# Expert rows gathered by slot lists built on TensorE, in place of a scatter into expert order

**Profile.** How to read it: one execution, slowest core, us unless ns; L and a number is a source line. 1 busy time by engine, 2 the same in 40 slices (tenths; PEclk the granted TensorE clock), 3 DMA queues, 4 the chain that set the end, 5 groups by cost and what they waited for, 6 DMA issues and landing times.

```text
span 2061.9 us, 34069 instructions
## 1 busy us (share of the span) xinstructions
PE 1301.8 (63%) x10601; PEld 852.2 (41%) x10602; DVE 1045.1 (51%) x2359; ACT 642.5 (31%) x1132; POOL 526.5 (26%) x584
## 2 busy tenths in 40 slices
PE   1566367777756565008999933888887401999891
PEld 0444245445434445005555511555554400555550
DVE  5777455666636773522222255767674442222225
ACT  1222034444443221003333310555555100333330
POOL 1334111111103340472222212212210065222220
PEclk9877578989988875559999975999999555999995
DMA  8500021121200000011111156333231011111114
GB/s 235 66 0 0 16 48 33 36 44 31 38 11 0 0 0 0 30 53 32 34 36 36 35 133 103 55 52 60 45 62 23 0 40 48 35 35 36 35 36 131
DMA packets 194423, 89.80 MB, mean 44 GB/s; under 512 B 128939, under 2 KB 186676, under 8 KB 194356
## 3 DMA queue, kind: packets, MB, share of 16 engines
q1 hardware_dynamic: 185652, 71.02, 17.0%
q0 software_dynamic: 8704, 17.91, 2.4%
HBM read 28.96 MB, written 30.03 MB: 29 GB/s over the span
## 4 chain that ended last, share of the span: by engine, by line
PE 42%; DVE 11%; issue 9%; POOL 9%; DMA 7%; SPq 6%; ACT 1%; DVEq 1%; POOLq 0%; ACTq 0%
PE PS L913 13%; PE PS L939 7%; POOL slots L1127 5%; DMA qT<-qs 5%; SPq L811 4%; PE PS L580 3%; PE PS L929 3%; PE PS L501 2%; PE PS L549 2%; PE PS L307 2%; PE PS L565 2%; SPq L1282 1%; POOL ks L767 1%; PE PS L537 1%; PE PS L878 1%
## 5 line engine op out<-in xcount | busy, mean ns | idle before, releaser
L913 PE MATMUL PS<-wgu,xTs 128*128 x584 | 306.3, 608 | 25.7 <-issue 24.6
L639 ACT ACTIVATE pt<-PS 128x768 f32<-128x768 f32 (+1 forms) x256 | 234.2, 918 | 257.5 <-PE PS L501 256.2
L1020 DVE TENSOR_TENSOR pt<-pt,PS 128x512 f32<-128x512 f32 x146 | 100.5, 688 | 338.6 <-PE PS L913 305.6
L1132 POOL DMA_INDIRECT outs<-ys,xs x144 | 137.9, 957 | 418.3 <-DVE ys L1028 412.1
L720 DVE TENSOR_REDUCE m<-PS 128x4 f32<-128x1024 f32 x128 | 156.2, 1224 | 95.2 <-PE PS L501 93.9
L720 DVE TENSOR_REDUCE sg<-PS 128x6 f32<-128x768 f32 x128 | 122.1, 955 | 128.8 <-PE PS L501 127.5
L501 PE MATMUL PS<-tables 64*128 64x192 bf16 (+2 forms) x2048 | 184.6, 260 | 0.0
L965 ACT ACTIVATE pt<-PS 128x512 f32<-128x512 f32 x146 | 87.2, 597 | 294.7 <-PE PS L913 294.7
L939 PE MATMUL PS<-wdn,pt 128*128 x1152 | 163.5, 285 | 21.4 <-issue 19.6
L1127 POOL DMA_INDIRECT slots<-xr,ix x128 | 122.8, 960 | 209.8 <-DVE ix L1011 188.5
L939 PEld LDWEIGHTS PS<-wdn,pt 128*128 128x128 f32 x1152 | 139.4, 191 | 79.7 <-issue 79.6
(11 more groups left out here) (196 smaller groups left out, 2298.5 us busy)
## 6 DMA issues: line engine op xcount, KB each, us to landing
slots<-empty SPq DMA_DIRECT2D x38, 258.0 KB, 9.9
xs<-slots SPq DMA_DIRECT2D x152, 64.5 KB, 1.8
pt<-outs SPq DMA_DIRECT2D x16, 512.0 KB, 4.2
outs<-ys,xs POOLq DMA_INDIRECT x144, 2.2
wgu<-in_L_ffn_w_gate SPq DMA_DIRECT2D x1, 2048.0 KB
wgu<-in_L_ffn_w_up SPq DMA_DIRECT2D x1, 2048.0 KB
wdn<-in_L_ffn_w_down SPq DMA_DIRECT2D x8, 256.0 KB
qT<-hqT SPq DMA_DIRECT2D x128, 4.0 KB
```

What stands on the lines that cost most here:

```text
L639: s.activation(k.pt[:, a % 4, :, 0:w], k.PS[:, self.bank:self.bank + 2, 0:w], ACT.Exp, scale=self.scale).then_inc(self.s_p, 1)
L913: t.matmul(k.PS[:, 1 + 2 * p + w, :], k.xTs[:, p, :], k.wgu[:, w, ds(e, 1), :].squeeze(1), start=True, stop=True).then_inc((self.s_gate_ps ...
L1020: v.tensor_tensor(k.hs[:, p, :], k.sgs[:, p, :], k.PS[:, 2 + 2 * p, :], ALU.mult).then_inc(self.s_h, 1)
L1132: g.indirect_dma_start(k.outs, bass.IndirectOffsetOnAxis(ap=k.xs[:, u, D:D + 1].bitcast(I32), axis=0), k.ys[:, u, :], None).then_inc(self. ...
```

**Timings so far.**

| | us |
|---|---|
| time, median of 3 | 2061.23 (2059.76 to 2064.73) |
| profiled execution, its own time | 2063.71 |
| its span in the trace | 2061.9, granted TensorE clock 0.822 |
| run 0: router part, first transposes to the first operation of the routing | 794.2 to 825.1 |
| run 0: routing on VectorE | 825.1 to 843.9 |
| run 0: scatter, first indirect DMA to the first transpose of a slot tile | 845.7 to 930.0 |
| run 1: the same stretch, roughly | 1665 to 1745 |
| run 0: 72 slot tiles, roughly | 930 to 1206 |

**Task.**

```python
def _L1_ffn_ref(x, router_w, w_gate, w_up, w_down):        # 8 experts, top 2, D = 128, D_FF = 512
    xf = x.reshape(-1, D)
    logits = xf @ router_w.T
    scores = jax.nn.softmax(logits, axis=-1)
    topk_scores, topk_ids = jax.lax.top_k(scores, TOP_K)
    topk_scores = topk_scores / topk_scores.sum(-1, keepdims=True)
    cw = (jax.nn.one_hot(topk_ids, N_EXPERTS, dtype=xf.dtype) * topk_scores[..., None]).sum(1)
    def body(acc, inputs):
        wg, wu, wd, w = inputs
        h = jax.nn.silu(xf @ wg) * (xf @ wu)
        acc = acc + w[:, None] * (h @ wd)
        return (acc, None)
    out, _ = jax.lax.scan(body, jnp.zeros_like(xf), (w_gate, w_up, w_down, cw.T))
    return out.reshape(Bx, Tx, D)
...
x = x + 0.5 * _L0_ffn_ref(_layernorm(x, axis=-1), ...)
x = x + _L0_attn_ref(_layernorm(x, axis=-1), ...)
x = x + 0.5 * _L0_ffn_ref(_layernorm(x, axis=-1), ...)
x = x + 0.5 * _L1_ffn_ref(_layernorm(x, axis=-1), ...)     # expert stage, run 0
x = x + _L1_attn_ref(_layernorm(x, axis=-1), ...)
x = x + 0.5 * _L1_ffn_ref(_layernorm(x, axis=-1), ...)     # expert stage, run 1
```

**Change tried.** The normalised rows of all 32 tiles are kept in SBUF (in buffers of the attention) and stored once to DRAM in token order, by SyncE, as the groups come. The router loop is unrolled, with four PSUM banks for the transposes and one bank that collects all logits; the copies of the logits are gone. After the routing, the slot of each pair is split into a tile number and a position within the tile. VectorE forms two one-hot tables for four token tiles at once: one over the 128 positions, one over the 76 slot tiles, the latter multiplied by the token's tile number and by its number within the tile. TensorE multiplies the tables, 64 matmuls that add up in one PSUM bank, which gives for every slot the number of its row. VectorE makes two integer lists out of it. GpSimd then gathers each slot tile with one indirect DMA by the list, four tiles ahead of the computation, and scatters the outputs by the other list; per slot tile it issues two indirect DMAs instead of one. The scatters of the input rows, SyncE's loads of slot tiles and both overwritings of the slots with empties are gone; unused slots read two tiles of padding rows that are stored once.

```diff
     def tensor(self, eng):
         k, t = self.k, self.k.nc.tensor
-        def transposes(g, u):
+
+        def transposes(g):
             eng.wait_ge(self.s_xn, g + 1)
+            if g >= 4:
+                eng.wait_ge(self.s_xnT, g - 3)
             for j in range(GT):
-                last = t.transpose(k.PS[:, u, j * P:(j + 1) * P], k.xn4[:, u, j, :], k.ident[:, :])
+                last = t.transpose(k.PS[:, g % 4, j * P:(j + 1) * P], k.xng[g][:, j, :], k.ident[:, :])
             last.then_inc(self.s_xnT_ps, 1)
 
-        def logits(g, u):
+        def logits(g):
             eng.wait_ge(self.s_xnT, g + 1)
-            eng.wait_ge(self.s_top, g - 1 + CR)
             for j in range(GT):
-                last = t.matmul(k.PS[:, 2 + u, j * NE:(j + 1) * NE], k.xnTg[:, u, j * P:(j + 1) * P], k.rw[:, :],
+                o = (g * GT + j) * NE
+                last = t.matmul(k.PS[:, 4, o:o + NE], k.xnTg[g % 4][:, j * P:(j + 1) * P], k.rw[:, :],
                                 start=True, stop=True)
             last.then_inc(self.s_lg_ps, 1)
-        transposes(0, 0)
-        with eng.Fori(0, NG // 2 - 1) as m:
-            for u in range(2):
-                transposes(2 * m + u + 1, 1 - u)
-                logits(2 * m + u, u)
-        transposes(NG - 1, 1)
-        logits(NG - 2, 0)
-        logits(NG - 1, 1)
+        transposes(0)
+        transposes(1)
+        for g in range(NG):
+            if g + 2 < NG:
+                transposes(g + 2)
+            logits(g)
 
         eng.wait_ge(self.s_mask, 1)
-        t.matmul(k.PS[:, 2, 0:NT * NE], k.before[:, :], k.chosen[:, :], start=True, stop=True)
-        t.matmul(k.PS[:, 3, 0:NT * NE], k.onesb[:, :], k.chosen[:, :], start=True, stop=True).then_inc(self.s_rank_ps, 1)
+        t.matmul(k.PS[:, 5, 0:NT * NE], k.before[:, :], k.chosen[:, :], start=True, stop=True)
+        t.matmul(k.PS[:, 6, 0:NT * NE], k.onesb[:, :], k.chosen[:, :], start=True, stop=True).then_inc(self.s_rank_ps, 1)
+        for g in range(NG):
+            eng.wait_ge(self.s_hot, g + 1)
+            for i in range(2 * GT):
+                last = t.matmul(k.PS[:, 7, 0:2 * NL], k.hotb[:, g % 2, i, :], k.hota[:, g % 2, i, :],
+                                start=g + i == 0, stop=g == NG - 1 and i == 2 * GT - 1, skip_group_check=True)
+            last.then_inc(self.s_list_ps, 1)
...
-        for s, n in ((self.s_top, CR), (self.s_h, CR), (self.s_y, CR)):
+        for s, n in ((self.s_h, CR), (self.s_y, CR)):
             eng.sem_inc(s, n)
-        def tokens(g, u):
+        for g in range(NG):
             for j in range(GT):
-                last = normalise(k, g * GT + j, k.xn4[:, u, j, :])
+                last = normalise(k, g * GT + j, k.xng[g][:, j, :])
             last.then_inc(self.s_xn, 1)
-
-        def copied(g, u):
-            eng.wait_ge(self.s_lg_ps, g + 1)
-            v.tensor_copy(k.lg[:, ds(g * GT, GT), :],
-                          k.PS[:, 2 + u, 0:GT * NE].rearrange("p (a b) -> p a b", b=NE)).then_inc(self.s_top, 1)
-        tokens(0, 0)
-        tokens(1, 1)
-        with eng.Fori(0, NG // 2 - 1) as m:
+        eng.wait_ge(self.s_lg_ps, NG)
+        self.route(eng, ch)
+
+        def hot(g, u):
+            if not isinstance(g, int):
+                eng.wait_ge(self.s_list_ps, g - 1)
+            at, n = ds(g * GT, GT), [P, 2, GT, NL]
+            a, b = k.qa[:, :, at], k.qb[:, :, at]
+            hotb = k.hotb[:, u, :, :].rearrange("p (r j) c -> p r j c", r=2)
+            hota = k.hota[:, u, :, :].rearrange("p (r j) c -> p r j c", r=2)
+            iota = k.iotab[:, :].unsqueeze(1).unsqueeze(1)
+            part = k.lists[:, P + NL:P + NL + 2].unsqueeze(2).unsqueeze(3).broadcast_to(n)
+            tile = k.lists[:, ds(g * GT + 2, GT)].unsqueeze(1).unsqueeze(3).broadcast_to(n)
+            ch.run(v.tensor_tensor(hota[:, :, :, 0:NL], iota[:, :, :, 0:NL].broadcast_to(n),
+                                   a.unsqueeze(3).broadcast_to(n), ALU.is_equal))
+            v.tensor_tensor(hotb, iota.broadcast_to([P, 2, GT, P]), b.unsqueeze(3).broadcast_to([P, 2, GT, P]), ALU.is_equal)
+            ch.run(v.tensor_tensor(hota[:, :, :, NL:2 * NL], hota[:, :, :, 0:NL], part, ALU.mult))
+            v.tensor_tensor(hota[:, :, :, 0:NL], hota[:, :, :, 0:NL], tile, ALU.mult).then_inc(self.s_hot, 1)
+        hot(0, 0)
+        hot(1, 1)
+        with eng.Fori(1, NG // 2) as m:
+            ch.enter(m - 1, 4)
             for u in range(2):
-                copied(2 * m + u, u)
-                tokens(2 * m + u + 2, u)
-        copied(NG - 2, 0)
-        copied(NG - 1, 1)
-        eng.wait_ge(self.s_top, NG + CR)
-        self.route(eng, ch)
-
-        def rows(m):
-            for u in range(RING):
-                t = RING * m + u
-                if not isinstance(m, int):
-                    eng.wait_ge(self.s_sc[u], self.sc0 + 32 * m)
-                for r in range(2):
-                    normalise(k, t, k.xr[:, u, r, 0:D])
-                v.tensor_copy(k.xr[:, u, :, D].bitcast(I32), k.dest[:, :, ds(t, 1)].squeeze(2))
-                v.tensor_copy(k.ix[:, u, :], k.pos[:, :, ds(t, 1)].squeeze(2)).then_inc(self.s_row, 1)
-        rows(0)
-        with eng.Fori(1, NT // RING) as m:
-            rows(m)
+                hot(2 * m + u, u)
+            ch.leave(NG // 2 - 1)
+        eng.wait_ge(self.s_list_ps, NG)
+        ch.run(v.tensor_copy(k.low_part[:, :], k.PS[:, 7, NL:2 * NL]))
+        ch.run(v.scalar_tensor_tensor(k.row[:, :], k.PS[:, 7, 0:NL], 2.0 * P, k.low_part[:, :], ALU.mult, ALU.add))
+        ch.run(v.tensor_tensor(k.dst[:, :], k.row[:, :], k.lists[:, P:P + NL], ALU.max))
+        v.tensor_scalar(k.src[:, :], k.dst[:, :], 1, None, ALU.logical_shift_right).then_inc(self.s_list, 1)
 
...
-        ch.run(v.tensor_reduce(k.mx[:, :], lg, AX.X, ALU.max))
-        v.tensor_tensor(lg, lg, bc(k.mx[:, :]), ALU.subtract).then_inc(self.s_lg, 1)
+        logits = k.PS[:, 4, 0:NT * NE].rearrange("p (t e) -> p t e", e=NE)
+        ch.run(v.tensor_reduce(k.mx[:, :], logits, AX.X, ALU.max))
+        v.tensor_tensor(lg, logits, bc(k.mx[:, :]), ALU.subtract).then_inc(self.s_lg, 1)
...
-        ch.run(v.tensor_copy(k.pos[:, :, :], k.top[:, :, :]))
+        ch.run(v.tensor_scalar(k.qa[:, :, :], k.top[:, :, :], 1.0 / P, -(0.5 - 1.0 / 256), ALU.mult, ALU.add))
+        ch.run(v.tensor_scalar(k.qa[:, :, :], k.qa[:, :, :], ROUND, None, ALU.add))
+        ch.run(v.tensor_scalar(k.qa[:, :, :], k.qa[:, :, :], ROUND, None, ALU.subtract))
+        ch.run(v.scalar_tensor_tensor(k.qb[:, :, :], k.qa[:, :, :], -1.0 * P, k.top[:, :, :], ALU.mult, ALU.add))
...
-        for t in range(NT):
-            u = t % RING
-            eng.wait_ge(self.s_row, t + 1)
-            for r in range(2):
-                g.indirect_dma_start(k.slots, bass.IndirectOffsetOnAxis(ap=k.ix[:, u, r:r + 1], axis=0),
-                                     k.xr[:, u, r, :], None).then_inc(self.s_sc[u], 16)
+        eng.wait_ge(k.sem("pad_rows_stored"), 32)
+        eng.wait_ge(self.s_stored, 16 * NG)
+        eng.wait_ge(self.s_list, 1)
+
+        def gather(i):
+            g.indirect_dma_start(k.xs[:, i % RING, :], None, k.rows[:, :],
+                                 bass.IndirectOffsetOnAxis(ap=k.src[:, i:i + 1], axis=0)).then_inc(self.s_ld[i % RING], 16)
+        for i in range(RING):
+            gather(i)
         for i in range(NS):
             u = i % RING
+            eng.wait_ge(self.s_xT_ps, i + 1)
+            gather(i + RING)
             eng.wait_ge(self.s_y, i + 1 + CR)
-            g.indirect_dma_start(k.outs, bass.IndirectOffsetOnAxis(ap=k.xs[:, u, D:D + 1].bitcast(I32), axis=0),
+            g.indirect_dma_start(k.outs, bass.IndirectOffsetOnAxis(ap=k.dst[:, i:i + 1], axis=0),
                                  k.ys[:, u, :], None).then_inc(self.s_st[u], 16)
-
 
     def sync(self, sp):
         k = self.k
+        for g in range(NG):
+            sp.wait_ge(self.s_xn, g + 1)
+            sp.dma_start(k.rows[2 * P + g * GT * P:2 * P + (g + 1) * GT * P, :].rearrange("(j p) d -> p j d", p=P),
+                         k.xng[g]).then_inc(self.s_stored, 16)
         for u in range(RING):
-            sp.wait_ge(self.s_sc[u], self.sc0 + 32 * (NT // RING))
-        for u in range(RING):
-            sp.dma_start(k.xs[:, u, :], k.slots[u * P:(u + 1) * P, :]).then_inc(self.s_ld[u], 16)
-        with sp.Fori(0, NS // RING) as m:
-            for u in range(RING):
-                i = RING * m + u
-                sp.wait_ge(self.s_xT_ps, i + 1)
-                sp.wait_ge(self.s_st[u], self.st0 + 16 * m + 16)
-                sp.dma_start(k.xs[:, u, :], k.slots[ds((i + RING) * P, P), :]).then_inc(self.s_ld[u], 16)
+            sp.wait_ge(self.s_st[u], self.st0 + 16 * (NS // RING))
         sp.wait_ge(self.s_h, NS + 1 + CR)
         for g in range(NG):
             u = g % RING
...
+        wide = [x[:, :, :].rearrange("p g t -> p (g t)").bitcast(F32) for x in self.qT + self.kT[0:2]]
```

(80 more changed lines are left out.)

**Forecast.** The scatter stretch of both expert stages was taken as bound by GpSimd's indirect DMAs. Saving 50 us there and 9 us in the router, 2 x 59 + 1.5, about 119 us, gave 1942 us, range 1926 to 1962 us.

**After the run.** Faster: a run takes 7.4% less time than it did.

The kernel after takes 1908.74 us (median of 4, 1906.91 to 1913.99), the kernel before 2061.82 us (median of 4); the ratio is 0.9261 (0.9239 to 0.9282).

A forecast was written before the change was run, and what follows sets the result against it.

The forecast's parts named there:

- The scatter stretch: First scatter to first slot-tile transpose, each expert stage: 84.3 us becomes 35 us with one-hot lists, saving about 50 us.
- The end of the list and the first gather: Between one-hot groups and slot tiles: two us for the list's end, four for the first gather's issue and landing.
- The 64 accumulating matmuls: List building in each expert stage: TensorE's matmuls hide behind VectorE's operations, 29 us for eight groups.
- The router part: Router of each expert stage: without VectorE's copies, eight groups take about 22 us instead of 30.9, saving 9 us.
- The slot tiles: Expert tiles: GpSimd's two indirect DMAs, about 2.5 us, fit into 3.9 us a tile, so no cost.
- The rival: Slot tiles: gathers hold GpSimd well over 3 us or land late; 1 us more each gives 2086 us; slower: 0.03.
- The empties: After the first expert stage: no longer overwriting the slots gives back 1 to 2 us.

The follow-up runs named there:

- run 0: The first of the two expert stages within one kernel execution, not a follow-up; its 72 slot tiles took 273.4 us before the change, 259.8 us after.
- run 1: The second expert stage within the same kernel execution, after the attention, not a follow-up; its 72 slot tiles took 273.2 us before the change, 258.0 us after.

**Why the direction was right and the size was not.**

**Main cause.** The kernel became 153 us faster (2061.8 to 1908.7) mainly because 64 indirect DMAs by which GpSimd scattered the input rows in each expert stage, ahead of all expert work, were replaced by a short list building on VectorE: in run 0 84.3 us of scatter and first load became 35.2 us. With half of the scatters left out, the kernel before took 1979.4 us in its one execution, 81.4 us less, which is 2 x 32 DMAs at 1.27 us. With six of eight groups left out of the list building, the kernel after took 1864.6 us in its one execution, 44.1 us less, which is 2 x 6 groups at 3.68 us. Both prices are thus shown: 64 x 1.27 = 81.3 us against 8 x 3.68 = 29.4 us, a difference of 52 us; the ends of the two stretches (3.0 and 5.8 us) take 3 us of it, which leaves 49 us a run, some 98 us of the 153. About 29 us came from the slot tiles and 25 us from the router part; the rest is a few microseconds of small differences.

**The scatter stretch: right.** The prediction took 1.05 ns a column and 0.15 us an operation from two rows of the kernel before, and so 1.23 us for 1024 columns, 0.79 us for 608, and 35 us in all. The trace after has exactly 1.23 and 0.79 us, and 35.2 us. The end of the list and the first gather, put at two and four us without a row, took 2.3 and 3.7 us. The Trainium skill, on its page VectorE: DVE Perf Modes (section "The TRN2 errata — SBUF-src ops pay a fixed extra latency per instruction"), gives (N + 151) / 0.96 ns for an f32 addition of two tensors of N columns; by that, an estimate, 1024 columns would take 1.22 us and 608 would take 0.79 us, and the trace agrees, also with bf16 outputs. The 64 accumulating matmuls hid behind VectorE as said: 1.20 us of TensorE against 3.69 us a group.

**The router part: right in kind, undersized.** The prediction saved 9 us a run by taking away VectorE's copies of the logits; 13.7 us (run 0) and 11.1 us (run 1) were saved. With the copies and their wait put back into the kernel after, it took 1926.1 us, 17.3 us more, and the part 8.8 us longer in run 0 and 7.4 in run 1: that is the round trip, a group of 3.9 us. The mis-sized term was the time of a group without it. It was summed as 2.75 us from the durations of transposes and logits, but those overlap at their seams: in run 1 a group took 2.45 us, and the part 20.3 us in place of 22. In run 0 there was the clock as well:

```profile
796.00:799.00 3.00, 2.52 (x11) 1.99 (x12) 3.00 (x13) 1.03 (x2) 0.00 (x0) 0.50 0.52 152
799.00:803.50 4.50, 4.50 (x39) 4.50 (x38) 4.50 (x18) 1.96 (x4) 0.00 (x0) 0.88 0.91 251
803.50:814.00 10.50, 10.14 (x50) 10.04 (x48) 0.34 (x2) 3.07 (x4) 0.00 (x0) 0.50 0.17 50
...
1528.00:1549.00 21.00, 20.26 (x96) 19.64 (x96) 7.72 (x32) 6.06 (x9) 0.00 (x0) 0.50 0.36 101
```

These are stretches of the kernel after (from:to, us, busy time of PE, PEld, DVE, ACT and POOL, then the granted clock, DMA share and GB/s). From 799 to 803.5 us the granted clock averaged 0.88 right after the dense transposes of the first three groups, that is, mostly at 2.4 GHz, and transposes of a group took 0.64 us there against 1.09; then it fell to 0.50 (1.2 GHz) although TensorE stayed busy, and in run 1, with the same instructions, it never rose. Three groups came every 1.3 to 1.5 us in place of 2.45, which is the 3.1 us between 17.2 and 20.3 us. The clock rose in the same way in the kernel with the copies put back, and not at all in the kernel before (0.50 over the whole part), so the missing copies are not what raised it; why it did not rise in run 1 is open.

**The slot tiles: the step that failed.** The prediction said that the slot tiles would cost nothing more and gave them nothing to gain, since a tile has 3.9 us and two indirect DMAs of GpSimd need 2.5. The first half is right: TensorE waits for no gather after the first ones. The second half overlooked that these 3.9 us (3.8 by the tiles alone, 273.4 / 72) held a wait that the change takes away. Before, a load of slot tile i+4 could start only when the store of tile i had landed, because the output row numbers for that store lay in the same buffer. The timeline of the kernel before shows one such chain:

```profile
1014.78 0.29 DVE L1028 COPY ys<-PS 128x128 f32<-128x128 f32 x1 [0.82 <-PE PS L939]
1015.35 0.96 POOL L1132 DMA_INDIRECT outs<-ys,xs  x1 [3.67 <-DVE ys L1028]
...
1016.22 0.14 PEld L905 LDWEIGHTS PS<-ident,xs 128*128 128x128 f32 x1 [0.24 <-issue]
...
1017.77 3.61 SPq L1147 DMA_DIRECT2D xs<-slots  x2
...
1019.62 0.14 PEld L905 LDWEIGHTS PS<-ident,xs 128*128 128x128 f32 x1 [0.41 <-DMA xs<-slots]
...
1020.54 0.97 PEld L939 LDWEIGHTS PS<-wdn,pt 128*128 128x128 f32 x8 [0.78 <-issue]
```

The ys copy ends at 1015.07, the store starts at 1015.35, the load at 1017.77 and the weight load of the transpose at 1019.62: 4.55 us. TensorE's own order wants that transpose 4.4 us after the ys copy: the transpose ahead of it has its weight load at 1016.22, and an undisturbed tile takes 3.24 us, which gives 1019.46. So TensorE was held up by small amounts, 22 times in 265 us, and the delay showed again as "issue" ahead of the down projection (0.78 us in place of 0.37 a tile earlier). The ys copies tell what it came to. In both kernels they repeat in fours, 3.15, 3.81, 3.24 and 4.63 us apart before and 3.15, 3.24, 3.24 and 4.45 us apart after: 0.74 us for each four tiles, 13.3 us for 72. After the change the row numbers stand in a list, the gather waits for nothing but the transpose of tile i, and the 72 tiles fell from 273.4 to 259.8 us in run 0 and from 273.2 to 258.0 in run 1: 28.8 us that the sum had at nothing. Two runs show that it is this dependency: with it alone taken out of the kernel before (the numbers copied out first, all loads and scatters kept) the kernel took 2031.1 us, 29.7 us less, and the tiles 258.3 us; with it put into the kernel after, where GpSimd itself then waits between store and gather, 2049.3 us, 140.5 us more. The traffic and the queue of SyncE's 144 loads are not the cause. On its page DMA: Bandwidth & Descriptors (section "Anatomy of one DMA — SWDGE (gpsimd) path") the Trainium skill puts the fixed time of such a DMA at about 2.0 us, most of it the receipt of the write; a store here took 2.2 us to its landing before and 2.3 us after, so the trace agrees with the time; no run here shows how it splits. That time stood in the chain.

**The rival and the small terms.** The way to the other side, gathers that hold GpSimd for over 3 us or land too late, did not come: a gather took 0.97 us, like the scatter. The empties that were rewritten between the expert stages were put at 1 to 2 us; the attention behind them was 3.8 us shorter, but it took 360.4 to 365.6 us over the runs here with no order by what was changed, so neither figure is shown.

The missed sum: 29 us of slot tiles and 7 us of router are 36 us; 119 + 36 = 155, against 153 measured and 156.8 in the two profiled executions.

**What to carry to other kernels.**

When a change takes a transfer off its old path, look not only at what its new form costs there but at which waits the old form carried: a row in which the busiest engine waits for a DMA by a few tenths of a microsecond, some twenty times, was a chain at its limit here, and shortening it paid on every pass. Find out what keeps a buffer from being refilled; a few bytes of indices in it can tie its load to the landing of a store, and moving them out gave 30 us here with one small copy. For a sequence of many indirect DMAs on one engine, take the price of one from a row (1.26 us with its gap, each of 128 rows, here), multiply by their number, and see whether the destination can be turned into a list that a later stage reads with transfers it overlaps.

**What was not expected of the hardware.**

- An indirect DMA of 128 rows of about 512 bytes cost GpSimd 0.94 to 1.0 us (1.1 to 1.2 the first of a run) and a gap of 0.30 us, whether it gathered or scattered, and landed 2.2 to 2.5 us after its issue (medians). Two of them for each tile, one every 1.8 us on average, ran beside TensorE at no visible cost to its matmuls (607 ns against 608 ns on average for the gate and up projections).
- One wait for a store's landing inside GpSimd's in-order sequence cost 0.97 us a tile (140.5 us over 144 tiles), far more than the 0.2 us a tile that the same dependency had cost when SyncE held it, since it also delays GpSimd's next store: 4.27 us from store to store where a tile needs 3.5 to 3.6 us on average.
- The same router instructions ran for some microseconds at a granted clock of 0.88 in run 0 and at 0.50 throughout in run 1; a busy TensorE did not keep the higher clock in run 0.
